# Latent, keys and values of a decoder layer: column halves, row halves, and a bias put into the banks first

## Chip, cores and metric

The kernel runs on 8 cores of one Trainium2 chip (trn2), one sequence of the batch on each core; the cores exchange nothing. The metric is the device time of the slowest core in microseconds. The median of the runs shown here is 144.08 us.

## What is computed

A decoder layer in three parts, each followed by a residual sum and a layer norm. Only the first, linear attention over a low-rank latent, is touched:

```python
q = (x @ Wq + bq)
kv = ((x @ Wd + bd) @ Wu + bu)          # Wd: 256 x 64, Wu: 64 x 512
k, v = kv[..., :DH], kv[..., DH:]       # per head, 16 heads of 16
q = elu(q) + 1;  k = elu(k) + 1
context = einsum('bthd,bthe->bhde', k, v)
out = einsum('bthd,bhde->bthe', q, context) / (q . sum_t k + 1e-6)
x = layernorm(x + out @ Wo + bo)
x = layernorm(x + cross_attention(x, ctx))
x = layernorm(x + mixture_ffn(x))       # 4 experts, top 2, low-rank parts
```

Per core there are 512 tokens (T) of 256 features (D); the latent has 64 (RL). All of this part is float32.

## The kernel before

The kernel is written by hand, engine by engine: every engine has one fixed list of instructions, and they meet at semaphores. The work around the change is the head of each list.

*Loads.* SyncE issues `xT` in two chunks of 128 features (256 KB each), then `w_u` (line 370, 130 KB), waits for the second chunk of `w_dq` (line 371; ScalarE issued it, 160 KB each, and `cols` behind it) and then issues eleven more loads, `ctxT` first. `w_u` holds 65 rows: the 64 of `Wu` and, below, the bias `bu`.

*TensorE* (from line 1062): nine warm-up products on zeros (`keep_warm`, 128x128 by 512 columns in bfloat16, the result is never read), the first half of the latent product (64 x 512, contraction over the first 128 features, into bank 0, line 1069), six more warm-up products, the second half, the q projection of features 0 to 127 into bank 5 (line 1070), four products `lat` x `w_u` of 65 rows for the four chunks of 128 tokens into banks 1 to 4 (line 1075), and the q projection of features 128 to 255 into bank 6. The row of ones in `lat` (line 736) multiplies the bias row. In the trace each float32 product stands as two records. Then the context products follow (line 1084), which wait for all four `k_ready` and `v_copied`.

*ScalarE* (from line 608): adds `bd` to the latent and moves it to SBUF (line 610), then `q_parts(0)` (`Relu` and `Exp` of q with bias), then for each of the four token chunks `k_parts` (`Relu` and `Exp` of the keys, lines 605 and 606), then `q_parts(1)`.

*VectorE* (from line 768): `q_sum(0)`, which makes elu(q)+1 as min(exp, 1) + relu, then for each chunk `v_copy` (the values out of the bank into `kv`, line 755) and `k_sum` (line 759), then `ctx_mask(0)` (lines 776 and 777), `q_sum(1)`, `ctx_mask(1)`. `v_copy` waits for the `Exp` of the same bank, so that ScalarE and VectorE never read one bank at once.

*GpSimd* makes constants, clears `KS` and adds a bias row to `x` when that has landed (line 462).

What comes later, line by line, is unchanged: the output projection and first layer norm to about 30 us, the cross attention, whose start is marked by the first row maximum on VectorE (line 830), and the feed-forward from about 105 us.

Of the kernel before, what the change touches and what calls it, by code (L numbers as in the profile page):

```python
# [13 lines left out]
P = 128  # L14
# [55 lines left out]
def decoder_layer(nc, d):  # L70
    T, D = d["x"].shape
    E, R = d["ffn_A"].shape[:2]
    F = d["ffn_WiT"].shape[1]
    RL = d["attn_Wu"].shape[0] - 1
    NT, C, FC = T // P, D // P, F // P
# [16 lines left out]
    def chunk(m):  # L92
        return slice(m * P, (m + 1) * P)
# [5 lines left out]
    with ExitStack() as ctx:  # L99
# [3 lines left out]
        def sem(name):  # L103
            return ctx.enter_context(nc.semaphore(name))
# [48 lines left out]
        with ExitStack() as early:  # L153
            def sb_early(name, shape, dt=F32):
                return early.enter_context(nc.sbuf_tensor(name, shape, dt))

            w_dq = sb_early("w_dq", [P, C, RL + D])
            w_d, w_q = w_dq[:, :, 0:RL], w_dq[:, :, RL:RL + D]
            w_u = sb_early("w_u", [RL + 1, 2 * D])
            w_o = sb_early("w_o", [P, C, D])  # L160
            w_q2 = sb_early("w_q2", [P, C, D])
            w_k2 = sb_early("w_k2", [P, C, D])
            w_v2 = sb_early("w_v2", [P, C, D])
            x = sb_early("x", [P, NT, D])
            xT = sb_early("xT", [P, C, T])
            x1T = xT
            ctxT = sb_early("ctxT", [P, C, T])
            qT = sb_early("qT", [P, C, T])
            qexp = sb_early("qexp", [P, C, T])
            qf = qexp  # L170
            lat = sb_early("lat", [RL + 1, T])
            q2 = qT
            kexp = sb_early("kexp", [P, NT, D])
            
            kv = sb_early("kv", [P, NT, KV])
            ctxbd = sb_early("ctxbd", [P, C, P + HL])
            zden = sb_early("zden", [P, NT, C, HL])
            pick = [sb_early(f"pick{i}", [P, GH, ROWS], BF16) for i in range(NSPLIT)]
            kf = sb_early("kf", [P, C, T])
            q_part = [sb_early(f"q_part{i}", [P, C, T], BF16) for i in range(NSPLIT)]  # L180
            k_part = [sb_early(f"k_part{i}", [P, C, T], BF16) for i in range(NSPLIT)]
# [35 lines left out]
        cols_in = sem("cols_in")  # L217
        rows_in = sem("rows_in")
        w_u_in = sem("w_u_in")
        x_in = sem("x_in")  # L220
# [73 lines left out]
        HT = GH // 2 * NT  # L294
        CTX_BANK = (7, 5)
        K_BANK = (0, 4)
        V_BANK = (2, OB)
        HALF_BANK = (6, 7, 5)
# [62 lines left out]
        def _(sp):  # L361
            def load(dst, src, signal):
                sp.dma_start(dst, src).then_inc(signal, 16)
# [3 lines left out]

            for c in range(C):
                load(xT[:, c, :], xT_v[:, c, :], xT_in[c])
            load(w_u[:, :], d["attn_Wu"], w_u_in)  # L370
# [212 lines left out]
        def _(act):  # L583
# [18 lines left out]

            def k_parts(j, bank):
                act.wait_ge(kv_done, j + 1)
                nc.scalar.activation(kv[:, j, 0:D], ps[:, bank, 0:D], ACT.Relu)
                nc.scalar.activation(kexp[:, j, :], ps[:, bank, 0:D], ACT.Exp).then_inc(k_exp, 1)

            act.wait_ge(cols_in, 16)
            act.wait_ge(lat_done, 1)
            nc.scalar.activation(lat[0:RL, :], ps[0:RL, 0, :], ACT.Identity, bias=b_d[0:RL, :]).then_inc(lat_ready, 1)  # L610
            q_parts(0, 5)
            for j in range(NT):
                k_parts(j, 1 + j)
            q_parts(1, 6)
# [119 lines left out]
        def _(dve):  # L734
            nc.vector.memset(warm[:, :], 0.0).then_inc(warm_ready, 1)  # L735
            nc.vector.memset(lat[RL:RL + 1, :], 1.0)
            nc.vector.memset(kv[:, :, D:KV].rearrange("p j (c a) -> p j c a", c=C)[:, :, :, P:P + 1], 1.0)\
# [14 lines left out]

            def v_copy(j, bank):
                dve.wait_ge(k_exp, j + 1)
                nc.vector.tensor_copy(kv[:, j, D:KV].rearrange("p (c a) -> p c a", c=C)[:, :, 0:P],
                                      ps[:, bank, D:2 * D].rearrange("p (c a) -> p c a", c=C)).then_inc(v_copied, 1)

            def k_sum(j):
                nc.vector.scalar_tensor_tensor(kv[:, j, 0:D], kexp[:, j, :], 1.0, kv[:, j, 0:D], ALU.min, ALU.add)\
                    .then_inc(k_ready, 1)  # L760
# [5 lines left out]


            q_sum(0)
            for j in range(NT):
                v_copy(j, 1 + j)  # L770
                k_sum(j)

# [261 lines left out]
        def _(pe):  # L1034
# [29 lines left out]
            for c in range(C):  # L1064
                if c:
                    keep_warm(7, 6)
                pe.wait_ge(w_dq_in[c], 16)
                pe.wait_ge(xT_in[c], 16)
                project_half(0, w_d, xT, slice(0, RL), c, lat_done, RL)
            project(5, w_q, xT, chunk(0), q_done)  # L1070
            pe.wait_ge(w_u_in, 16)
            pe.wait_ge(lat_ready, 1)
            pe.wait_ge(setup_dve, 1)
            for j in range(NT):
                nc.tensor.matmul(ps[:, 1 + j, :], lat[:, chunk(j)], w_u[:, :], start=True, stop=True).then_inc(kv_done, 1)  # L1075
            project(6, w_q, xT, chunk(1), q_done)
# [432 lines left out]
```

## Time and profile before

| | us |
|---|---|
| median of 3 runs (144.0 to 144.29) | 144.08 |
| the profiled execution, slowest core | 143.97 |
| its span, first to last instruction, core 4 | 141.8 |
| spans of the eight cores | 140.5 to 141.8 |
| TensorE busy | 128.2 (90%) |
| VectorE busy | 99.2 (70%) |
| ScalarE busy | 73.0 (51%) |
| GpSimd busy | 64.3 (45%) |

All times below are counted from the first instruction of a core. A view of the chain shows the work that ended last, followed back from the end; a view in order of time shows each instruction or run of like instructions of one engine, with the idle time before it in brackets and what ended it.

### The profile page before, as it was taken

The numbers are of one execution on the slowest core, as the hardware profiler recorded it, in microseconds if no ns is written. First come the engines' busy times: TensorE is split into PE (matmuls) and PEld (weight loads), VectorE is DVE, ScalarE is ACT, GpSimd is POOL, SyncE is SP. The second block draws the span as 40 slices with busy tenths as digits, with TensorE's granted clock in tenths as the row PEclk, the third lists the DMA queues.
The fourth block names the chain that finished last, engine by engine and source line by source line (L and its number), as shares of the span: only waits on it lengthen the run. The fifth ranks groups of instructions, "written<-read, shape, count | busy, mean of one in ns | idle before, by whom it ended". The sixth has DMA issues, their size and how long they took to land.

```text
span 141.8 us, 2171 instructions; the slowest of 8 cores (140.5 to 141.8 us)
## 1 busy us (share of the span) xinstructions
PE 128.2 (90%) x748; PEld 68.9 (49%) x748; DVE 99.2 (70%) x229; ACT 73.0 (51%) x110; POOL 64.3 (45%) x103
## 2 busy tenths in 40 slices
PE   6999999988899999999999999999979989999900
PEld 2234676755436433322332223326549954799900
DVE  2004576976898998989898974582843939999782
ACT  3017604163267789797779776844073026663030
POOL 6899491544709624256570600000245001999230
PEclk9999999999999999999999999999999999999996
DMA  4549940232232321992000000000000000000003
GB/s 123 156 145 227 299 136 0 74 106 82 96 111 99 107 103 27 295 306 34 0 5 0 0 0 0 5 0 0 0 0 5 2 0 0 0 5 0 0 0 148
DMA packets 8968, 9.55 MB, mean 67 GB/s; under 512 B 2237, under 2 KB 7613, under 8 KB 8958
## 3 DMA queue, kind: packets, MB, share of 16 engines
q1 hardware_dynamic: 8526, 9.09, 21.4%
q10 hardware_dynamic: 432, 0.33, 1.0%
q8 instruction: 6, 0.10, 0.3%
q14 instruction: 4, 0.03, 0.1%
HBM read 5.94 MB, written 0.52 MB: 46 GB/s over the span
## 4 chain that ended last, share of the span: by engine, by line
PE 70%; DVE 18%; ACT 5%; issue 3%; POOL 2%; POOLq 1%; DVEq 0%
PE ps L1232 10%; PE ps L1191 8%; PE ps L1363 8%; PE ps L1220 8%; DVE nm L830 7%; PE ps L1385 7%; PE ps L1059 5%; PE ps L1038 3%; PE ps L1044 2%; PE ps L1075 2%; DVE stats L742 2%; PE ps L1126 2%; PE ps L1256 2%; PE ps L1132 2%; PE ps L1375 2%
## 5 line engine op out<-in xcount | busy, mean ns | idle before, releaser
L830 DVE TENSOR_REDUCE nm<-ps 128x1 f32<-128x512 f32 x64 | 40.7, 685 | 5.1 <-PE ps L1191 5.1
L679 ACT ACTIVATE prob<-ps 128x1024 f32<-128x1024 f32 x32 | 32.1, 1022 | 8.8 <-PE ps L1220 8.3
L1191 PE MATMUL ps<-KS,QS 96*128 96x512 bf16 x64 | 21.9, 381 | 1.9 <-ACT QS L596 1.0
L1220 PE MATMUL ps<-QS,KS 99*128 99x512 bf16 x64 | 18.8, 380 | 0.0
L574 POOL TENSOR_TENSOR hid_part<-prob,hid_part 128x512 fp32r<-128x512 f32 x7 | 11.9, 1737 | 11.5 <-ACT hid_part L596 11.5
L1232 PE MATMUL ps<-prob,V 128*32 128x512 f32 x128 | 16.8, 604 | 0.0
L1191 PEld LDWEIGHTS ps<-KS,QS 96*128 96x128 bf16 x64 | 6.1, 96 | 18.3 <-DVE nm L830 12.0
L468 POOL TENSOR_TENSOR rstd<-vareps,half 128x2 f32<-128x2 f32 x4 | 2.8, 695 | 26.0 <-DVE vareps L748 25.9
L1385 PE MATMUL ps<-w_out_part,hid_part 128*128 128x256 f32 x96 | 12.5, 289 | 0.0
L1363 PE MATMUL ps<-x2T_part,w_i_part 128*128 128x256 f32 (+1 forms) x72 | 12.5, 327 | 0.0
L1385 PEld LDWEIGHTS ps<-w_out_part,hid_part 128*128 128x128 f32 x96 | 12.0, 189 | 0.3
L596 ACT ACTIVATE QS<-ps 3x512 bf16<-3x512 bf16 (+1 forms) x18 | 10.6, 587 | 2.7 <-PE ps L1155 1.8
L1059 PE MATMUL ps<-warm 128*128 128x512 bf16 x32 | 10.1, 450 | 1.2 <-DVE warm L735 1.2
L1363 PEld LDWEIGHTS ps<-x2T_part,w_i_part 128*128 128x128 f32 x72 | 10.2, 190 | 1.2 <-issue 0.2
L764 DVE SCALAR_TENSOR_TENSOR qT<-qexp,qT 128x512 f32<-128x512 f32 x2 | 1.4, 685 | 10.6 <-ACT qexp L601 10.6
L1220 PEld LDWEIGHTS ps<-QS,KS 99*128 99x128 bf16 x64 | 5.6, 98 | 6.2 <-issue 2.6
L1010 DVE TENSOR_TENSOR prob<-prob,O 128x512 f32<-128x512 f32 x8 | 7.8, 972 | 0.3
L526 POOL CAST nm_part<-nm 128x8 bf16<-128x8 f32 x6 | 1.1, 191 | 14.3 <-DVE nm L830 14.3
L596 ACT ACTIVATE hid_part<-prob 128x512 fp32r<-128x512 f32 x7 | 4.4, 633 | 4.9 <-PE ps L1385 3.1
L458 POOL MEMSET KS<- 3x8192 bf16 x1 | 6.9, 6919 | 0.1
L596 ACT ACTIVATE attT<-ps 128x512 f32<-128x512 f32 (+1 forms) x6 | 2.9, 490 | 7.3 <-PE ps L1104 5.5
L1059 PEld LDWEIGHTS ps<-warm 128*128 128x128 bf16 x32 | 3.4, 111 | 6.4 <-issue 3.2
(192 smaller groups left out, 212.0 us busy)
## 6 DMA issues: line engine op xcount, KB each, us to landing
KS<-k_part SPq DMA_DIRECT2D x24, 64.0 KB, 2.6
QS<-q_part SPq DMA_DIRECT2D x18, 64.0 KB, 2.6
w_i<-in_ffn_WiT SPq DMA_DIRECT2D x1, 1024.0 KB, 6.8
w_out<-in_ffn_WoT SPq DMA_DIRECT2D x1, 1024.0 KB, 10.3
xT<-in_xT SPq DMA_DIRECT2D x2, 256.0 KB, 4.4
ctxT<-in_ctxT SPq DMA_DIRECT2D x1, 512.0 KB, 4.9
x<-in_x SPq DMA_DIRECT2D x1, 512.0 KB, 8.3
out<-x SPq DMA_DIRECT2D x2, 256.0 KB, 2.1
```

The source lines that it names most:

```text
L458: step(nc.gpsimd.memset(KS[ROWS:MROWS, :, :], 1.0))
L574: nc.gpsimd.tensor_tensor(hid_part[1][:, f % HID, :], hid[:, f, :], hid_part[0][:, f % HID, :].bitcast(F32), ALU.subtract).then_inc(hid_lo, 1)
L596: return nc.scalar.activation(dst, src, ACT.Copy)
L679: nc.scalar.activation(prob[:, u % PROBS, 2 * i:2 * i + 2, :], ps[:, SC[p % 2]:SC[p % 2] + 2, :], ACT.Exp, scale=SCALE).then_inc(exp_done, 1)
L830: nc.vector.reduce_max(nm[:, g % 2, t, j:j + 1], ps[:, RING_BANK["max", n], :], AX_X, negate=True)\
L1010: nc.vector.tensor_tensor(hid[:, f, :], hid[:, f, :], t2[:, f % 2, :], ALU.add).then_inc(h_ready, 1)
L1059: nc.tensor.matmul(ps[:, bank, :], warm[:, 0:P], warm[:, :], start=True, stop=True)
L1191: nc.tensor.matmul(ps[:, bank, :], QS[0:ROWS, slot(g, j), chunk(t)], KS[0:ROWS, slot(g, j), :], start=True, stop=True).then_inc(mx_done, 1)
L1220: last = nc.tensor.matmul(ps[:, SC[p % 2] + a, :], KS[0:MROWS, head, chunk(kt)], QS[0:MROWS, head, :], start=True, stop=True)
L1232: last = nc.tensor.matmul(ps[32 * j:32 * j + 32, VALUE_BANK[g], :], V[:, kt, GH * g + j, :], prob[:, u % PROBS, j, :], start=(kt == 0), st ...
L1363: nc.tensor.matmul(ps[:, f % Z, ts], w_i_part[w][:, c * F + f * P:c * F + (f + 1) * P], x2T_part[a][:, c, ts], start=(n == 0 and c == 0 an ...
L1385: last = nc.tensor.matmul(ps[:, Z + j // 2, (j % 2) * D:(j % 2 + 1) * D], hid_part[a][:, f % HID, chunk(j)], w_out_part[w][:, f * D:(f + 1 ...
```

## The change

The latent is kept as two column halves, one above the other: `lat` is 128 x 256, rows 0 to 63 for tokens 0 to 255 and rows 64 to 127 for tokens 256 to 511. Each half of the latent product becomes two products of 256 columns, the second into partitions 64 to 127 of bank 0. `w_u` is stored twice, above and below, without the bias row (128 x 512). The key/value products take 64 rows each, from the upper or lower half, in the order of chunks 0, 2, 1, 3. The bias `bu` is a load of its own, one row in each of partitions 0, 32, 64 and 96, between the two loads of `xT`. Four products of one row (`ones` x `b_u`) put it into banks 1 to 4 between the two halves of the latent product, beside one warm-up product before and three after, in place of six. The key/value products then add to what is in the banks.

On ScalarE all `k_parts` go ahead of `q_parts(0)`. On VectorE the value copies of chunks 2 and 3 wait for the product only and run ahead of ScalarE's work on that bank (ScalarE waits for them), those of chunks 0 and 1 wait for `Exp` as before; `q_sum(0)` goes behind the keys. The second context product uses bank 0 in place of bank 5.

```diff
-            w_u = sb_early("w_u", [RL + 1, 2 * D])
+            w_u = sb_early("w_u", [2 * RL, 2 * D])
+            b_u = sb_early("b_u", [P, 2 * D])
+            ones = sb_early("ones", [P, P])
-            lat = sb_early("lat", [RL + 1, T])
+            lat = sb_early("lat", [2 * RL, T // 2])
-        CTX_BANK = (7, 5)
+        CTX_BANK = (7, 0)
+        KV_ORDER = (0, 2, 1, 3)
...
-            for c in range(C):
-                load(xT[:, c, :], xT_v[:, c, :], xT_in[c])
+            load(xT[:, 0, :], xT_v[:, 0, :], xT_in[0])
+            load(b_u[0:P:P // 4, :], d["attn_bu"], b_u_in)
+            load(xT[:, 1, :], xT_v[:, 1, :], xT_in[1])
...
-            def k_parts(j, bank):
-                act.wait_ge(kv_done, j + 1)
-                nc.scalar.activation(kv[:, j, 0:D], ps[:, bank, 0:D], ACT.Relu)
-                nc.scalar.activation(kexp[:, j, :], ps[:, bank, 0:D], ACT.Exp).then_inc(k_exp, 1)
+            def k_parts(n, j):
+                act.wait_ge(kv_done, n + 1)
+                if n % 2:
+                    act.wait_ge(v_copied, n)
+                nc.scalar.activation(kv[:, j, 0:D], ps[:, 1 + j, 0:D], ACT.Relu)
+                nc.scalar.activation(kexp[:, j, :], ps[:, 1 + j, 0:D], ACT.Exp).then_inc(k_exp, 1)
...
-            nc.scalar.activation(lat[0:RL, :], ps[0:RL, 0, :], ACT.Identity, bias=b_d[0:RL, :]).then_inc(lat_ready, 1)
+            nc.scalar.activation(lat[:, :], ps[:, 0, 0:T // 2], ACT.Identity, bias=b_d[:, :]).then_inc(lat_ready, 1)
+            for n, j in enumerate(KV_ORDER):
+                k_parts(n, j)
             q_parts(0, 5)
-            for j in range(NT):
-                k_parts(j, 1 + j)
             q_parts(1, 6)
...
-            nc.vector.memset(lat[RL:RL + 1, :], 1.0)
+            nc.vector.memset(ones[:, :], 1.0).then_inc(ones_ready, 1)
...
-            def v_copy(j, bank):
-                dve.wait_ge(k_exp, j + 1)
+            def v_copy(n, j, bank):
+                if n % 2:
+                    dve.wait_ge(kv_done, n + 1)
+                else:
+                    dve.wait_ge(k_exp, n + 1)
...
-            def k_sum(j):
+            def k_sum(n, j):
+                dve.wait_ge(k_exp, n + 1)
...
+            v_copy(1, 2, 3)
+            v_copy(0, 0, 1)
+            k_sum(0, 0)
+            v_copy(3, 3, 4)
+            k_sum(1, 2)
+            v_copy(2, 1, 2)
+            k_sum(2, 1)
+            k_sum(3, 3)
             q_sum(0)
-            for j in range(NT):
-                v_copy(j, 1 + j)
-                k_sum(j)
...
             for c in range(C):
                 if c:
-                    keep_warm(7, 6)
+                    keep_warm(7, 1)
+                    pe.wait_ge(b_u_in, 16)
+                    pe.wait_ge(ones_ready, 1)
+                    for j in range(NT):
+                        row = slice(32 * j, 32 * j + 1)
+                        nc.tensor.matmul(ps[:, 1 + j, :], ones[row, :], b_u[row, :], start=True, stop=False)
+                    keep_warm(7, 3)
                 pe.wait_ge(w_dq_in[c], 16)
                 pe.wait_ge(xT_in[c], 16)
-                project_half(0, w_d, xT, slice(0, RL), c, lat_done, RL)
+                for h in range(2):
+                    last = nc.tensor.matmul(ps[h * RL:(h + 1) * RL, 0, tokens(0)], w_d[:, c, :], xT[:, c, tokens(h)],
+                                            start=(c == 0), stop=(c == C - 1), skip_group_check=True)
+                if c == C - 1:
+                    last.then_inc(lat_done, 1)
             project(5, w_q, xT, chunk(0), q_done)
...
-            for j in range(NT):
-                nc.tensor.matmul(ps[:, 1 + j, :], lat[:, chunk(j)], w_u[:, :], start=True, stop=True).then_inc(kv_done, 1)
+            for j in KV_ORDER:
+                half_rows = slice(j // 2 * RL, (j // 2 + 1) * RL)
+                nc.tensor.matmul(ps[:, 1 + j, :], lat[half_rows, chunk(j % 2)], w_u[half_rows, :], start=False,
+                                 stop=True).then_inc(kv_done, 1)
             project(6, w_q, xT, chunk(1), q_done)
```

## Rows read from the trace of the kernel before

**Rows 1.** The page, chain that ended last: shares of the span by engine.

```profile
PE 70%; DVE 18%; ACT 5%; issue 3%; POOL 2%; POOLq 1%; DVEq 0%
```

**Rows 2.** Spans and granted TensorE clock of the cores.

```profile
core 1: 141.6 us, clock 0.994
core 2: 140.5 us, clock 0.988
...
core 4: 141.8 us, clock 0.992
```

**Rows 3.** Chain that ended last, core 4: start us, us, engine, line, records.

```profile
1.25 4.02 PE ps L1059 x9
5.27 1.60 PE ps L1044 x2
6.88 1.40 PE ps L1059 x6
8.28 1.00 PE ps L1044 x2
9.28 1.91 PE ps L1038 x4
11.19 3.44 PE ps L1075 x8
14.63 1.72 PE ps L1038 x4
```

**Rows 4.** In order of time, weight loads of TensorE, core 4: start, us, what.

```profile
16.17 1.86 PEld L1084 LDWEIGHTS ps<-kv 128*128 128x128 f32 x16 [0.65 <-DVE kv L759]
```

**Rows 5.** In order of time, ScalarE and VectorE, core 4.

```profile
14.66 0.38 ACT L605 ACTIVATE kv<-ps 128x256 f32<-128x256 f32 x1 [0.20 <-PE ps L1075]
14.95 0.38 ACT L606 ACTIVATE kexp<-ps 128x256 f32<-128x256 f32 x1
16.38 0.69 ACT L600 ACTIVATE qT<-ps,cols 128x512 f32<-128x512 f32 x1 [1.06 <-PE ps L1038]
16.97 0.68 ACT L601 ACTIVATE qexp<-ps,cols 128x512 f32<-128x512 f32 x1
...
13.14 0.42 DVE L755 COPY kv<-ps 128x256 f32<-128x256 f32 x1
...
15.36 0.42 DVE L755 COPY kv<-ps 128x256 f32<-128x256 f32 x1
15.70 0.42 DVE L759 SCALAR_TENSOR_TENSOR kv<-kexp,kv 128x256 f32<-128x256 f32 x1
17.44 0.29 DVE L776 TENSOR_TENSOR ctxbd<-ps,blockmask 128x128 f32<-128x128 f32 x1 [1.33 <-PE ps L1084]
17.65 0.61 DVE L777 TENSOR_SCALAR ctxbd<-blockmask,ps 128x8 f32<-128x8 f32 x1
```

**Rows 6.** In order of time, VectorE: cores 1 (two rows), 2 and 4.

```profile
17.79 0.23 DVE L777 TENSOR_SCALAR ctxbd<-blockmask,ps 128x8 f32<-128x8 f32 x1
...
36.21 1.29 DVE L830 TENSOR_REDUCE nm<-ps 128x1 f32<-128x512 f32 x2 [0.46 <-PE ps L1191]
...
35.08 2.48 DVE L830 TENSOR_REDUCE nm<-ps 128x1 f32<-128x512 f32 x4 [0.46 <-PE ps L1191]
...
36.46 0.69 DVE L830 TENSOR_REDUCE nm<-ps 128x1 f32<-128x512 f32 x1 [0.46 <-PE ps L1191]
```

**Rows 7.** Chain that ended last, core 4: the first values products, in column strips.

```profile
55.08 1.00 PE ps L1232 x8
```

**Rows 8.** SyncE in order of time, then landing of the `xT` and `cols` loads.

```profile
6.93 0.40 SPq L363 DMA_DIRECT2D ctxT<-in_ctxT  x1
...
DMA to landing us min/median/max: 3.4/4.4/5.4
...
DMA to landing us min/median/max: 5.8/5.8/5.8
```

**Rows 9.** GpSimd in order of time, core 4.

```profile
16.83 2.62 POOL L462 TENSOR_TENSOR x<-x,rows 128x256 f32<-128x256 f32 x3 [1.96 <-DMA x<-in_x]
```

More of the change, by code:

```diff
@@ L73, in decoder_layer @@
     F = d["ffn_WiT"].shape[1]
-    RL = d["attn_Wu"].shape[0] - 1
+    RL = d["attn_Wu"].shape[0] // 2
     NT, C, FC = T // P, D // P, F // P
@@ L218, in decoder_layer @@
         rows_in = sem("rows_in")
+        b_u_in, ones_ready = sem("b_u_in"), sem("ones_ready")
         w_u_in = sem("w_u_in")
@@ L1485 @@
         "attn_Wdq": np.concatenate([a["attn_Wd"], a["attn_Wq"]], 1),
-        "attn_Wu": np.concatenate([kv(a["attn_Wu"]), kv(a["attn_bu"])[None]]), "attn_Wo": a["attn_Wo"],
+        "attn_Wu": np.tile(kv(a["attn_Wu"]), (2, 1)), "attn_bu": np.tile(kv(a["attn_bu"]), (4, 1)), "attn_Wo": a["attn_Wo"],
         "cols": np.concatenate([col(a["attn_bq"]), col(by_feature(a["xattn_bq"])), col(by_feature(a["xattn_bk"])),
-                                col(np.pad(a["attn_bd"], (0, P - len(a["attn_bd"]))))], 1),
+                                col(np.tile(a["attn_bd"], 2))], 1),
         "rows": np.concatenate([a["attn_bo"], a["xattn_bv"], a["xattn_bo"], np.tile(a["ffn_bg"], a["x"].shape[1] // P)]),
```

## Prediction

> **What bounds the kernel now.** The page first: 70% of the chain that ended last is TensorE's [rows 1]. Then the cores: their spans differ by 1.3 us, and the slowest one sets the time [rows 2]. Then the chain from the start to 17 us, the part that the diff touches [rows 3]: every piece in it is TensorE, one behind the other, up to the context products. A two-pass float32 product of 512 columns takes 0.86 us at 2.4 GHz (the four `w_u` products: 3.44 us, eight passes of 0.43). The nine warm-up products took 4.02 us and the next six 1.40 us, so the engine ran at 1.2 GHz until some point inside the first latent product, and at 2.4 GHz after. I read the level from these durations. The context products then wait for the last `k_sum` on VectorE [rows 4, 5]: it ends at 16.12, the load of `kv` starts at 16.17. But VectorE is itself held by the products here: ScalarE sits idle 0.20 us ahead of its last `Relu` of the keys until a product is done [rows 5].
>
> Does time won before 17 us reach the end? The first row maximum starts at 36.46, 36.21 and 35.08 us on cores 4, 1 and 2, and their spans are 141.8, 141.6 and 140.5 [rows 2, 6]: from there to the end it is 105.4 us on all three. Core 2 is 1.4 us early and still finds all its weights loaded. So what the front gains, the end gains, down to core 2's lead at least.
>
> **The change, step by step, on core 4.** *First latent product.* The two halves go to columns 0 to 63 and 64 to 127 of the array, so I let them run side by side. The row for that is the values product: four float32 products of 512 columns in four column strips take 1.00 us together [rows 7], not 3.44. A half product of 256 columns is 0.43 us at 2.4 GHz, 0.86 at 1.2. The load ahead of it starts as before, when the warm-up products end at about 5.2 [rows 3], and the halves end at 6.12 at 1.2 GHz, where the whole product ended at 6.87. *Changing shape.* The second latent product took 1.00 for 0.86 and the q product behind it 1.91 for 1.72 [rows 3]: 0.14 and 0.19 for each change. I book about 0.1 for the load that waits and 0.05 to 0.1 for the slow first pass. The diff goes from four such changes to eight ahead of the context products (bias rows and back, key/value halves and back). The rule against this change in the Trainium skill is the one in "TensorEngine Tiling (Array Packing)", section Key Properties: changing the tiling mode, not just the tile, drains the engine. The two rows agree, and by it as by them four more changes cost 0.4 to 0.8 us.
>
> *Warm-up product, bias, three warm-up products.* 6.12 plus 0.13 for the change, 0.3 for one warm-up product (0.45 or 0.23 by the clock [rows 3]), 0.1 for the change: the bias products start at 6.66. They have one row each, in row strips 0, 32, 64 and 96, and go to four banks. No trace of before has two row strips at once. Bounds: 0.86 us if the four run as the column strips do, 3.44 us if one after another. I take 0.91, since the packed column strips are the nearest row. "TensorE: Matmul & The Clock Gate" in the Trainium skill, section Measured speedup vs the span model, gives 3.07 times for four row strips; by that the four would take 1.12 us and the sum would lose 0.2. Then 0.1, three warm-up products (0.66), 0.1 and the first pass: the second latent product starts at 8.49 instead of 8.28 [rows 3]. It takes 0.58 with its change, not 1.00: q starts at 9.07 instead of 9.28.
>
> *What arrives.* The loads for the second product landed at about 6.7 (`xT`) and 6.93 (`w_dq`, where SyncE's wait ends) [rows 8], so 1.5 us are spare. The bias load is issued where the second `xT` was, at 1.26, and moves that and `w_u` back by one issue (0.45). `w_u` grows from 130 to 256 KB; the loads before `ctxT` are 0.96 MB and took 6.1 us from the first issue to the last landing, so 126 KB more is up to 0.8 us for what lies behind, `ctxT` and the ten loads after it too. Core 2's lead of 1.4 us shows room for that and for the 0.7 gained. `b_u` itself should land between the first `xT` (4.2) and the second (6.7); it is wanted at 6.56. Cost nothing, at most 0.2 on this core. `cols`, third in its queue, took 5.8 us [rows 8]: a bias load that slow lands at 7.0 and costs 0.5.
>
> *Latent to SBUF.* ScalarE's copy halves to 256 columns, 0.38 us as the key parts [rows 5]; it hides under the q products (1.8 us) either way, and without that cover would cost its whole length.
>
> *q, keys and values.* q needs 1.91 as before and ends at 10.98; after the change to row halves the first pair of `w_u` products starts at 11.08 (before 11.19). If row halves run in pairs, the first pair is done at about 11.95 and the second at 12.8; before, the four ended at 12.05, 12.9, 13.8 and 14.6. In sequence they would take 3.44 again. The second q projection follows and ends at 14.7 (before 16.35 [rows 3]).
>
> *ScalarE and VectorE.* This is the next limit. `Relu` of keys 0 starts 0.1 to 0.2 after its product, at 12.1, and the value copy that waits for its `Exp` starts 0.70 later (14.66 to 15.36 [rows 5]), at 12.8. Until then VectorE has done only the one value copy ahead. Seven operations are left, `v_copy(0)` to `k_sum(3, 3)`, at 0.366 us from start to start (13.14 to 15.70 in seven steps [rows 5]; 0.34 where none waits): the last starts at 15.0 and ends at 15.42. `k_parts(3, 3)` on ScalarE waits for the third value copy, at 14.0, and its `Exp` is seen at 14.76, so it doesn't bind. Context products: 15.46 instead of 16.17, a gain of 0.7. TensorE stands still for some 0.7 us before that.
>
> *q behind the keys.* ScalarE does `q_parts(0)` from 14.55 and the second from 15.73 (0.69 and 0.68, started 0.59 apart [rows 5]). `q_sum(0)` runs at 15.9 to 16.6 and is just ahead of `ctx_mask(0)`, which waits for the context (1.27 us after their start [rows 5]) until 16.73. Booked at nothing; if ScalarE is 0.2 late, VectorE is too.
>
> *GpSimd.* On core 4 the 8-column `ctxbd` operation took 0.61 us while GpSimd added the bias to `x` (from 16.83) [rows 5, 9]; on core 1 it took 0.23 [rows 6]. With this VectorE work 0.7 earlier and `x` landing up to 0.8 later, some cores lose that stall and others catch one. Worth from +0.4 to -0.3 on a core, and nothing on the slowest of eight.
>
> **The sum.** The second latent product starts 0.21 later and takes 0.42 less, and the change to row halves takes 0.1 back: 0.1 gained at the first `w_u` product. The other 0.6 is from the pairs, after which VectorE and no longer TensorE sets the start of the context products. Together 0.7 us. The profiled run took 143.97 for a span of 141.8, 0.11 under the median of the runs; 143.97 - 0.7 = 143.3. Its own range: bias at 1.12 and one more change of shape at its dearer price (0.19) leave 0.35; VectorE at 0.34 and the stall gone on the late cores give 1.1. So 142.8 to 143.7.
>
> **The rivals.** *A: the strips eat it.* Concurrency is only partial, weight loads of the strips go one after another, or the bias lands late: gain 0.3 or less, 143.7 to 144.2. For it: eight changes of shape, none seen between row strips. *B, slower: row strips run one after another.* Place: bias 3.44 for 0.91, +2.5; and four `w_u` products in sequence, with the last two value copies and key sums behind them, +0.9. 143.3 + 3.4 = 146.7. With the pairs intact, a bias group of 1.6 us eats the gain and one of 1.9 makes the kernel slower. Against it: the column strips pack fully [rows 7]. *C, slower: the clock.* The late cores still run at 1.2 GHz at 6.1 us, and what follows there is now other work with a wait in it. Should the engine stay at 1.2 GHz until the q products, bias, fill and second latent product take 2.0 us more: 143.3 + 2.0 = 145.3, half of that if only some of it is hit. Against it: on core 4 the rise falls at 6.4 to 6.7 (the first product's 1.60 is 0.1 short of 1.71), before the bias products. *D: the gain is lost downstream* behind a load or a queue: 144.0. Against it: core 2.
>
> **How the numbers follow.** Forecast 0.60 (142.8 to 143.7), A 0.17, B 0.08, C 0.09, D 0.03, better than 142.8 0.03. The predicted time is the forecast's, 143.3. For 8 in 10 the range goes from 142.8 to 144.4, which takes in A, D and the mild end of C and leaves out B and the hard end of C. About 0.2% (0.29 us) is what a measurement can tell: faster means below 143.8. Faster: the forecast, 0.03 and a little of A: 0.65. Same: most of A, D: 0.17. Slower: B, C: 0.18.
>
> **What would show it.** Right: the values-like packing in the bias group (about 0.9 us for four) and two pairs of 0.86 for `w_u`; the second latent product at 8.5; `kv` loads at 15.4 to 15.5 released by VectorE; first row maximum 0.7 us earlier on each core, and 105.4 us from there to the end. Wrong: a bias group over 1.2 us, a wait for the DMA of `b_u`, warm-up products of 0.43 us after 7 us, a wait of VectorE for `q_exp` ahead of `ctx_mask`, or `ctxbd` operations of 0.6 us on more cores.

## The result and the profile after

The changed kernel takes 143.54 us (median, 143.25 to 143.59) against 144.08: a ratio of 0.996 with a 95% interval of 0.9944 to 0.9976. It is faster by 0.54 us (0.35 to 0.81 by the interval), where 0.7 was forecast. The profiled execution took 143.59 us with a span of 141.4. The medians here and below are of all executions; the ratios leave out those in which the cores of one die ran slower throughout or which lie over 1.5% above the kernel's fastest.

The spans, slowest, next to slowest and fastest core (before: [rows 2]):

```profile
core 2: 140.0 us, clock 0.990
...
core 5: 141.2 us, clock 0.991
...
core 7: 141.4 us, clock 0.984
```

The chain that ended last, on core 7, from 5 to 16 us (start us, us, engine, line; to be held against [rows 3]):

```profile
5.27 1.05 PE ps L1092 x4
6.32 0.54 PE ps L1075
6.86 1.21 PE ps L1087 x8
8.07 0.75 PE ps L1075 x3
8.82 0.58 PE ps L1092 x4
9.41 1.91 PE ps L1054 x4
11.32 1.11 PE ps L1102 x4
...
14.86 1.21 DVE kv L770 x2
```

L1092 is now the latent product, L1075 a warm-up product, L1087 the bias, L1054 the q product, L1102 keys and values, L770 `k_sum`. The four bias products take 1.21 us together, the pair of key/value products 1.11 with its change of shape. The rest is no longer TensorE: the chain goes over to ScalarE and VectorE at 12.4 us and stays on VectorE until the context products. Its last link is odd: two `k_sum` in 1.21 us, or 1.28 in the view in order of time below, where they take 0.75 on the other seven cores.

The instructions around it in order of time: VectorE on cores 7 and 3, GpSimd on core 7, then the weight loads of the context products on core 7 and on core 3 (before: [rows 4, 5, 9]).

```profile
14.78 1.28 DVE L770 SCALAR_TENSOR_TENSOR kv<-kexp,kv 128x256 f32<-128x256 f32 x2
...
14.66 0.75 DVE L770 SCALAR_TENSOR_TENSOR kv<-kexp,kv 128x256 f32<-128x256 f32 x2
...
14.95 2.83 POOL L467 TENSOR_TENSOR x<-x,rows 128x256 f32<-128x256 f32 x3
...
16.11 1.86 PEld L1112 LDWEIGHTS ps<-kv 128*128 128x128 f32 x16 [1.79 <-DVE kv L770]
...
15.47 0.63 PEld L1112 LDWEIGHTS ps<-kv 128*128 128x128 f32 x5 [1.26 <-DVE kv L770]
```

Core 3 starts its context products at 15.47. Core 7, whose first key/value product was only 0.11 us later, starts them at 16.11: GpSimd began to add the bias row to `x` at 14.95, the moment its long clearing of `KS` was over, and the last `k_sum` stood still until that add was done. The Trainium skill, "SBUF — State Buffer", section Who interferes with whom, says that a VectorE instruction with two SBUF inputs contends with a GpSimd instruction that reads SBUF. The trace agrees: `k_sum` has two such inputs, and it took 0.95 us instead of 0.42 beside the add. The stall did not come on top of an undisturbed kernel before, though: there core 4 took 20.28 us from its context products to its first row maximum and core 7 now takes 19.90, the rest being 19.87 to 20.41 before and 20.00 to 20.58 now. The experiments below give 19.8 us for that stretch when GpSimd keeps away. So on the latest core the adds took about 0.5 us before and 0.65 now (0.53 and 0.12).

First row maximum on cores 7, 2 and 5 (before: [rows 6]):

```profile
36.01 1.29 DVE L846 TENSOR_REDUCE nm<-ps 128x1 f32<-128x512 f32 x2 [0.46 <-PE ps L1219]
...
34.57 3.08 DVE L846 TENSOR_REDUCE nm<-ps 128x1 f32<-128x512 f32 x5 [0.46 <-PE ps L1219]
...
35.84 1.29 DVE L846 TENSOR_REDUCE nm<-ps 128x1 f32<-128x512 f32 x2 [0.46 <-PE ps L1219]
```

From there to the end it is 105.4 us, as before. Over the eight cores of these two executions this point moved from 35.93 to 35.20 on average, 0.73 us; the latest core's moved from 36.46 to 36.01, 0.45. The average gained what was forecast. The latest core, which sets the time, gained less here.

### The profile page after: what moved, and what is told of

Read it like the earlier page. It is cut to its first block, busy times and chain, and to the rows that moved or that the text cites. A ratio compares the mean times of both kernels' runs of the same rounds, so it can differ in the third digit from the quotient of the medians.

```text
span 141.4 us, 2195 instructions; the slowest of 8 cores (140.0 to 141.4 us)
## 1 busy us (share of the span) xinstructions
PE 127.1 (90%) x758; PEld 68.3 (48%) x758; DVE 99.4 (70%) x229; ACT 72.6 (51%) x110; POOL 65.1 (46%) x103
## 4 chain that ended last, share of the span: by engine, by line
PE 68%; DVE 19%; ACT 5%; issue 3%; POOL 2%; POOLq 1%; DVEq 0%
PE ps L1260 10%; PE ps L1219 8%; PE ps L1391 8%; PE ps L1248 8%; DVE nm L846 7%; PE ps L1413 7%; PE ps L1075 5%; DVE stats L749 2%; PE ps L1154 2%; PE ps L1284 2%; PE ps L1160 2%; PE ps L1403 2%; POOL rstd L473 1%; PE ps L1112 1%; PE ps L1397 1%
## 5 line engine op out<-in xcount | busy, mean ns | idle before, releaser
L1413 PE MATMUL ps<-w_out_part,hid_part 128*128 128x256 f32 x96 | 12.5, 289 | 0.0
L1391 PE MATMUL ps<-x2T_part,w_i_part 128*128 128x256 f32 (+1 forms) x72 | 12.5, 327 | 0.0
L1075 PE MATMUL ps<-warm 128*128 128x512 bf16 x30 | 10.1, 463 | 1.2 <-DVE warm L742 1.2
L765 DVE COPY kv<-ps 128x256 f32<-128x256 f32 x4 | 1.7, 422 | 11.3 <-PE ps L1102 11.1
L1075 PEld LDWEIGHTS ps<-warm 128*128 128x128 bf16 x30 | 3.2, 111 | 6.3 <-issue 3.4
```

The lines of the kernel that those rows point to most:

```text
L1075: nc.tensor.matmul(ps[:, bank, :], warm[:, 0:P], warm[:, :], start=True, stop=True)
L1391: nc.tensor.matmul(ps[:, f % Z, ts], w_i_part[w][:, c * F + f * P:c * F + (f + 1) * P], x2T_part[a][:, c, ts], start=(n == 0 and c == 0 an ...
L1413: last = nc.tensor.matmul(ps[:, Z + j // 2, (j % 2) * D:(j % 2 + 1) * D], hid_part[a][:, f % HID, chunk(j)], w_out_part[w][:, f * D:(f + 1 ...
```

## Experiments

All times are medians; where several kernels are compared, the ratio to the kernel before on the same chip is used, as that kernel itself took 143.93 to 144.26 us there.

**Which part carries the gain: the order alone, the products alone.** The order of ScalarE and VectorE without the new products (VectorE's part; ScalarE's order and waits change as in the full change):

```diff
-            q_sum(0)
-            for j in range(NT):
-                v_copy(j, 1 + j)
-                k_sum(j)
+            v_copy(1, 2)
+            v_copy(0, 1)
+            k_sum(0)
+            v_copy(3, 4)
+            k_sum(1)
+            v_copy(2, 3)
+            k_sum(2)
+            k_sum(3)
+            q_sum(0)
```

> The kernel before, with the order of ScalarE and VectorE alone taken from the change (keys first, values of chunks 1 and 3 ahead, q behind; second context in bank 0). The products stay four of 65 rows in sequence. Theory 1, the gain needs the products in pairs: the value copy of chunk 3 now waits for the last product (14.6 us) with three VectorE operations behind it, so the last k_sum starts at about 16.2 instead of 15.7 and the time is 0.2 to 0.5 over the kernel before: 144.3 to 144.6. Theory 2, the order on VectorE is itself the gain: time 143.4 to 143.8.

Measured 144.65 us, ratio 1.0026 (1.0009 to 1.0043): slower. VectorE on core 0:

```profile
12.91 0.76 DVE L760 COPY kv<-ps 128x256 f32<-128x256 f32 x2 [10.96 <-PE ps L1086]
13.59 0.42 DVE L765 SCALAR_TENSOR_TENSOR kv<-kexp,kv 128x256 f32<-128x256 f32 x1
14.63 0.42 DVE L760 COPY kv<-ps 128x256 f32<-128x256 f32 x1 [0.63 <-PE ps L1086]
```

The value copy of chunk 3 waits 0.63 us for the last product of the sequence, and four operations queue behind it. From the first key/value product to the context products it is 5.45 us on seven cores, against 5.15 before. Theory 1 holds (0.26% is 0.4 us, of 0.2 to 0.5 expected).

And the products without the order:

```diff
-            for n, j in enumerate(KV_ORDER):
-                k_parts(n, j)
             q_parts(0, 5)
+            for n, j in enumerate(KV_ORDER):
+                k_parts(n, j)
...
+            q_sum(0)
+            for n, j in enumerate(KV_ORDER):
+                v_copy(n, j, 1 + j)
+                k_sum(n, j)
```

> The changed kernel with ScalarE and VectorE in the order of before (q first, each value copy behind its Exp): only the products, halves and bias are changed. Theory 1, with the pairs done early VectorE sets the start of the context products, and eight operations of 0.35 us now begin after q's Relu and Exp: last k_sum 0.4 to 0.5 us later than in the changed kernel on a core without a GpSimd stall, time 143.8 to 144.1, most of the gain gone. Theory 2, the products alone carry the gain (TensorE ends its part 1.2 us earlier): time 143.5.

Measured 144.12, ratio 0.9991 (0.9974 to 1.0008): nothing gained. VectorE on core 3, first and last key operation, and the load of the context products:

```profile
12.68 0.69 DVE L770 SCALAR_TENSOR_TENSOR qT<-qexp,qT 128x512 f32<-128x512 f32 x1 [11.33 <-ACT qexp L606]
13.29 0.42 DVE L760 COPY kv<-ps 128x256 f32<-128x256 f32 x1
...
15.63 0.42 DVE L765 SCALAR_TENSOR_TENSOR kv<-kexp,kv 128x256 f32<-128x256 f32 x1
...
16.09 1.08 PEld L1102 LDWEIGHTS ps<-kv 128*128 128x128 f32 x9 [1.74 <-DVE kv L765]
```

No weight load starts for 1.74 us ahead of the context products; eight operations at 0.334 us begin only after q's. From the first key/value product to the context products it is 4.82 us on the four cores where GpSimd's adds don't hold `k_sum`, and 5.02 to 5.30 on the four where they do, against 5.15 before and 4.33 with both parts. So in this stage the products alone do gain up to 0.33 us, but it does not show in the time, where the later second latent product (8.2 to 8.9 us, against 7.1 to 8.4 before) stands against it. Neither half is worth anything alone, and together they give 0.4%: the products free VectorE from TensorE, the order frees it from q.

**What holds the latest core: GpSimd.**

```diff
             pool.wait_ge(rows_in, 16)
+            pool.wait_ge(ctx_ready, C)
             add_bias(x, x, bo_row, xb_ready)
```

> The changed kernel, and GpSimd starts adding the bias to x only once the two masked contexts are there (about 18 us instead of 14.95 to 16 us). Theory 1, the latest cores lose up to 0.5 us because a GpSimd add that begins right after its long clearing of KS (14.87) holds up the last k_sum or q_sum on VectorE (on core 7: two k_sum in 1.28 us instead of 0.75): the latest core's first row maximum comes 0.3 to 0.5 us earlier, kv loads follow the last k_sum by one fixed distance on all eight cores, time 143.1 to 143.3. Theory 2, the latest core is late only because TensorE's front is late (bias, changes of shape): time unchanged, 143.5, and the latest core's first row maximum stays near 36.0. If the adds, now later, become what the first residual sum waits for (about 24 us), the time rises instead.

Measured 143.26, ratio 0.9934 (0.9911 to 0.9957). GpSimd and VectorE of core 2, now the latest, and its load:

```profile
18.58 2.78 POOL L467 TENSOR_TENSOR x<-x,rows 128x256 f32<-128x256 f32 x4 [3.71 <-DVE ctxbd L794]
...
14.86 0.75 DVE L771 SCALAR_TENSOR_TENSOR kv<-kexp,kv 128x256 f32<-128x256 f32 x2
...
15.66 0.52 PEld L1113 LDWEIGHTS ps<-kv 128*128 128x128 f32 x4 [1.26 <-DVE kv L771]
```

All eight cores now take 4.33 us from the first key/value load to the context load (in the changed kernel core 7 took 4.86, the rest 4.33), and from there to the first row maximum all take 19.8 us (19.9 to 20.6 in the changed kernel). The latest first row maximum comes at 35.46 instead of 36.01. The mechanism is shown in the trace; of the times, the ratio is 0.26% lower with intervals that overlap. The same wait in the kernel before:

```diff
             pool.wait_ge(rows_in, 16)
+            pool.wait_ge(ctx_ready, C)
             add_bias(x, x, bo_row, xb_ready)
```

> The kernel before, only with GpSimd's adds after the masked contexts. There they began at 16.1 to 17 us and met the ctxbd operation (0.61 us on core 4 instead of 0.23). Theory 1, the stall counts in both kernels, but less before: 0.2 to 0.3 us on the cores that had it, time 143.8 to 144.0, and all cores take the same time from kv load to first row maximum. Theory 2, the stall was made by the change alone: time 144.1.

Measured 143.71 against 144.26, ratio 0.997 (0.9957 to 0.9983). The adds cost the kernel before 0.4 us too, among others through the `ctxbd` operations of [rows 5]: from the context products to the first row maximum it is now 19.8 us on all eight cores. Theory 1, a little over its price. All of the change's own gain can be had beside it: 0.9934 against 0.997 is 0.52 us, as good as the 0.54 with the adds early in both kernels. So, as far as ratios with these intervals can tell, the adds cost both kernels about the same, and nothing points to them as what keeps the gain under the forecast.

**What arrives: the order of the loads.** In the changed kernel SyncE's queue on core 7, and the landing of the two `xT` loads there (before: [rows 8]):

```profile
1.25 0.69 SPq L367 DMA_DIRECT2D b_u<-in_attn_bu  x1
...
2.00 0.40 SPq L367 DMA_DIRECT2D xT<-in_xT  x1
...
4.84 0.39 SPq L367 DMA_DIRECT2D ctxT<-in_ctxT  x1
...
DMA to landing us min/median/max: 3.3/4.9/6.4
```

The second `xT` is issued at 2.00 and lands at 8.4 instead of 6.7, while the second `w_dq`, from ScalarE's queue, lands at 4.84 instead of 6.93. `ctxT`, which waits for that, is issued at 4.45 to 5.71 on the eight cores, against 6.72 to 7.51 before. The second `xT` lands at 7.8 to 8.4 on four cores and at 6.4 to 6.7 on the other four (before, 6.5 to 7.3). TensorE waited for it on core 5 ("0.28 <-DMA xT") and on core 0 (0.19); on core 0 it had waited 0.16 us for the bias as well. The bias load behind `xT`:

```diff
-            load(b_u[0:P:P // 4, :], d["attn_bu"], b_u_in)
             load(xT[:, 1, :], xT_v[:, 1, :], xT_in[1])
+            load(b_u[0:P:P // 4, :], d["attn_bu"], b_u_in)
```

> The changed kernel with the bias load issued behind the second xT instead of ahead of it. Theory 1, the bias load's issue (0.69 us on SyncE) moved the second xT from 1.26 to 2.0, let the second w_dq pass it (SyncE goes on to ctxT at 4.5 to 5.2 instead of 6.9) and so made xT land at 8.2 to 8.4 on three cores and x land 2 us earlier, which brings GpSimd's adds onto the keys: here the second w_dq lands at 6.5 to 7 again, ctxT is issued then, no core waits for xT, x lands at 16.5 or later and no k_sum is held up. TensorE waits for the bias instead where that lands after 6.7. Time 143.2 to 143.6. Theory 2, the order of these two loads decides nothing: ctxT still issued near 5 us, and the time as the changed kernel's, 143.5.

Measured 147.31, ratio 1.0241 (1.0196 to 1.0287), far outside both theories. The order of arrivals did turn back as theory 1 says (`ctxT` issued at 6.1 to 7.0, both `xT` landed within 4.6 to 5.5 us of issue). But on core 5 the bias landed at 7.25, and what then happened is in its windows (us, busy TensorE, weight loads, VectorE, ScalarE, GpSimd, granted clock, DMA share, GB/s):

```profile
6.10:7.29 1.19, 0.32 (x1) 0.02 (x1) 0.00 (x0) 0.00 (x0) 1.00 (x4) 1.00 0.53 190
7.29:8.40 1.11, 1.10 (x9) 0.35 (x10) 0.00 (x0) 0.00 (x0) 1.05 (x2) 1.00 0.00 0
8.40:9.10 0.70, 0.70 (x7) 0.17 (x3) 0.00 (x0) 0.00 (x0) 0.70 (x1) 1.00 0.58 97
9.10:10.10 1.00, 1.00 (x5) 0.29 (x4) 0.00 (x0) 0.00 (x0) 1.00 (x1) 0.52 0.79 162
10.10:13.20 3.10, 3.10 (x6) 1.18 (x4) 0.00 (x0) 0.47 (x1) 3.10 (x1) 0.60 0.87 237
```

TensorE waited 0.9 us, ran the one-row products, and from 9.1 us the granted clock is 0.5, that is 1.2 GHz, until about 12.5. Cores 2, 5 and 6, which waited 0.74 to 0.98 us for the bias, fell; core 3, which waited 0.51, did not. And a second cost came in. Core 5 was so late that GpSimd's adds met its key sums (GpSimd, then VectorE):

```profile
16.68 3.60 POOL L467 TENSOR_TENSOR x<-x,rows 128x256 f32<-128x256 f32 x4 [1.82 <-DMA x<-in_x]
...
16.78 1.79 DVE L770 SCALAR_TENSOR_TENSOR kv<-kexp,kv 128x256 f32<-128x256 f32 x2
```

Core 1 kept its clock, and its second latent product started 0.17 us before core 5's, yet its first row maximum comes at 35.77 against 38.40. Of these 2.6 us, 1.6 is half-speed work on the latent and q products and 1.0 the two key sums (1.79 for 0.75). A late bias costs its wait, the half-speed work behind it and, here, a stall that the delay brought on.

The other way to undo the crowding, `ctxT` held back:

```diff
             sp.wait_ge(w_dq_in[C - 1], 16)
+            sp.wait_ge(xT_in[C - 1], 16)
             load(ctxT[:, :, :], c_v, ctxT_in)
```

> The changed kernel, with SyncE waiting for the second xT as well as the second w_dq before it issues ctxT. Theory 1, xT lands at 8.2 to 8.4 on some cores because ctxT, issued at 4.5 to 5.2, shares the transfer with it, and x lands early for the same reason: here xT lands by 7.4 on all cores, no core's TensorE waits for it, x lands later and GpSimd's adds miss the last k_sum. Time 143.2 to 143.5 (0 to 0.3 under the changed kernel; the latest core's TensorE front is as before). Theory 2, xT is late for its own late issue at 2.0 us: it still lands at 8 us and over on some cores, time 143.5.

Measured 143.24, ratio 0.9958 (0.9934 to 0.9983), as the changed kernel (0.996). The second `xT` still landed at 8.2 us on core 0 and 8.0 on core 7, and `ctxT` was issued only behind it. So it isn't `ctxT` that makes `xT` late; theory 2 on that point. The rest went as theory 1 says: GpSimd's adds began at 15.0 to 20.5 us instead of 14.95 to 16.6, no `k_sum` was held on any core and none waited for `xT`. That this left the ratio where it was is one more sign that the held `k_sum` does not explain the missing part of the gain. Why the second wave of loads takes 4 us on one core and 6 on another stays open.

**Rival B and the clock.** The bias products all in one row strip:

```diff
-                        row = slice(32 * j, 32 * j + 1)
+                        row = slice(0, 1)
```

> The changed kernel with all four one-row bias products taken from row strip 0 (partition 0), so that none can run beside another. Theory 1, in the changed kernel they run together only because each has its own strip (1.05 us for four, starts 7 ns apart): here 3.4 to 3.6 us, everything behind 2.4 us later on every core, 105.4 us from the first row maximum to the end as before, time 145.7 to 146.1. Theory 2, a product of one row is cheap by itself, strip or not: 1.1 us, time 143.5.

Measured 148.92, ratio 1.033 (1.0299 to 1.0361): the direction of theory 1 and 3 us over its number. The chain and the windows of core 2, and between them the group on core 7, where the clock was still 1.00:

```profile
6.10 4.82 PE ps L1087 x8
10.91 1.39 PE ps L1075 x3
12.31 1.05 PE ps L1092 x4
```

```profile
6.12 3.70 PE L1087 MATMUL ps<-b_u,ones 1*128 1x512 f32 x8
```

```profile
7.00:8.50 1.50, 1.50 (x5) 0.76 (x4) 0.00 (x0) 0.00 (x0) 1.44 (x2) 0.97 1.03 344
8.50:10.00 1.50, 1.50 (x3) 0.33 (x1) 0.00 (x0) 0.00 (x0) 1.50 (x1) 0.50 1.08 385
10.00:12.00 2.00, 2.00 (x5) 0.28 (x3) 0.00 (x0) 0.00 (x0) 2.00 (x1) 0.50 1.01 282
```

TensorE was busy all through, with products of one row, and was taken down to 1.2 GHz all the same, on all eight cores (mean clock 0.96 to 0.98). Is it the row, or the delay? Four products of full rows on zeros, of the same length, in their place (the bias is then missing from the result):

```diff
-                        row = slice(32 * j, 32 * j + 1)
-                        nc.tensor.matmul(ps[:, 1 + j, :], ones[row, :], b_u[row, :], start=True, stop=False)
+                        nc.tensor.matmul(ps[:, 1 + j, :], ones[:, :], zero, start=True, stop=False)
```

> The changed kernel with the four bias products of one row replaced by four products of 128 rows and 128 columns on zeros, 512 columns long, into the same banks (the key and value bias is missing from the result). As with all four in one row strip they take 3.4 us in sequence. With one strip the granted clock fell to 0.5 from about 8.5 us on and the time was 148.9. Theory 1, the clock fell there because the engine did one-row products for so long: with full rows the clock stays at 1.00, everything is 2.4 us behind the changed kernel and the time is 145.7 to 146.2. Theory 2, the fall has to do with the later order of waits (or the four banks), not with the rows: clock 0.5 here too, time over 148.

Measured 146.83, ratio 1.0181 (1.0146 to 1.0216). The group in the chain, GpSimd's adds and the last two key sums in order of time, and a window, all of core 2:

```profile
7.35 3.43 PE ps L1088 x8
...
16.66 3.33 POOL L468 TENSOR_TENSOR x<-x,rows 128x256 f32<-128x256 f32 x4 [1.77 <-DMA x<-in_x]
...
17.93 1.48 DVE L772 SCALAR_TENSOR_TENSOR kv<-kexp,kv 128x256 f32<-128x256 f32 x2
```

```profile
10.00:12.00 2.00, 2.00 (x10) 0.55 (x8) 0.00 (x0) 0.00 (x0) 2.00 (x1) 1.00 1.13 288
```

The clock stays at 1.00: theory 1, 0.6 us over its upper number. That surplus is again GpSimd: 2.6 us later, every core's key sums fall on the adds (1.48 for two instead of 0.75), and from the first key/value product to the context products it is 5.3 to 5.7 us instead of 4.33. Four products in sequence take 3.43 us with full rows, and about as long with one row where the clock holds (3.70 in the view in order of time, where the full rows have 3.64 and the packed group 1.14), so in the changed kernel they do run side by side. And the fall goes with the one-row products in sequence, not with the delay; the values changed too, to zeros, and the two are not told apart.

**The price of the bias group, and of the warm-up products.** Without the bias products (so the bias is missing from the result), the GpSimd wait kept:

```diff
-                    for j in range(NT):
-                        row = slice(32 * j, 32 * j + 1)
-                        nc.tensor.matmul(ps[:, 1 + j, :], ones[row, :], b_u[row, :], start=True, stop=False)
                     keep_warm(7, 3)
...
-                nc.tensor.matmul(ps[:, 1 + j, :], lat[half_rows, chunk(j % 2)], w_u[half_rows, :], start=False,
+                nc.tensor.matmul(ps[:, 1 + j, :], lat[half_rows, chunk(j % 2)], w_u[half_rows, :], start=True,
```

> The kernel with the late GpSimd adds, the four bias products left out (the load and its wait stay, and the key and value bias is missing from the result). It measures what the bias group and its two changes of shape cost. Theory 1, TensorE's own work sets the start of the second latent product: 1.2 us earlier, bounded by xT's landing at 6.6 to 8.4 us, so 0.4 to 1.0 on the latest core, time 142.3 to 142.9. Theory 2, arrival binds on all late cores: no core's second product starts before 8.2 and the time stays at 143.1 to 143.3.

Measured 142.62, ratio 0.9883 (0.9863 to 0.9904), against 0.9934 with them: the group costs 0.7 us. The latest second latent product is the one that waited for `xT`, at 8.18, and two cores have it at 8.10 and 8.12 for the same reason; the others start at 6.8 to 7.8. Between the theories, nearer the first. Two of the cores stood 1.19 and 1.27 us waiting for `xT` and kept their clock, so a wait of that length does not by itself bring the clock down.

One warm-up product behind the bias, the GpSimd wait kept:

```diff
-                    keep_warm(7, 3)
+                    keep_warm(7, 1)
```

> The kernel with the late GpSimd adds, and one warm-up product behind the bias products instead of three (0.43 us less on TensorE). Theory 1, on the late cores the warm-up products stand on the path and the inputs are there: second latent product 0.43 us earlier where xT has landed, on cores where it lands at 8.2 to 8.4 only 0.1 to 0.4; time 142.9 to 143.1 against 143.26. Theory 2, arrival of xT sets that start already: time unchanged at 143.2 to 143.3, TensorE waits for the DMA of xT on most cores. Theory 3, with less work ahead the engine falls to 1.2 GHz (granted clock 0.5) on some core as with the bias load third: time over 144.

Measured 142.85, ratio 0.99 (0.9878 to 0.9921), the lowest of the kernels that compute the whole layer, though its interval overlaps that of the kernel with three (0.9934). But the profiled execution took 144.28: its core 0 waited for `xT` until 8.18 and paid with the clock.

```profile
2.00 6.18 DMA xT<-in_xT
...
9.14 3.40 PE ps L1055 x4
```

```profile
7.00:8.50 1.50, 0.76 (x7) 0.31 (x5) 0.00 (x0) 0.00 (x0) 1.44 (x2) 1.00 0.96 357
8.50:10.00 1.50, 1.50 (x5) 0.52 (x3) 0.00 (x0) 0.47 (x1) 1.50 (x1) 0.56 1.13 324
10.00:12.00 2.00, 2.00 (x4) 0.68 (x2) 0.00 (x0) 0.00 (x0) 2.00 (x1) 0.50 1.04 149
```

So theory 1 for most executions and theory 3 for some. Two attempts to keep the gain and lose the risk, by holding `ctxT` back, GpSimd's wait kept: with one warm-up product,

> All three together: GpSimd's adds late, one warm-up product behind the bias, ctxT issued only after the second xT. With one warm-up product alone the median was 142.85, but in the profiled run core 0 waited for xT until 8.18 and then ran at a granted clock of 0.5 for 3.5 us. Theory 1, that wait goes and with it the fall: no core under clock 0.98, time 142.4 to 142.8, and no run near 144. Theory 2, the wait stays or the fall comes without it: time as with one warm-up product or above.

143.56, ratio 0.9961 (0.9933 to 0.9989), executions from 142.38 to 144.77, core 2 of the profiled one at a clock of 0.50 from 8.5 us; and with none,

```diff
+            sp.wait_ge(xT_in[C - 1], 16)
...
-                    keep_warm(7, 3)
```

> The same with no warm-up product behind the bias products. Theory 1, TensorE's own work still sets the start on the late cores: another 0.3 us less on them (0.22 and a change of shape), time 142.1 to 142.5. Theory 2, xT's landing sets it now: 142.5 to 142.8. Theory 3, the one-row products and the wait that follows bring the clock down on some cores: time over 144.

median 144.54, ratio 0.9984 (0.9951 to 1.0018), which is 143.7 us. Cores 0 and 2 are at 0.5 from about 7.5 us on, while they still wait for `xT`, and their first row maximum comes at 37.7 against 33.8 to 34.5 on the others. Theory 2 for the first. For the second the fall of theory 3 came, and 7 of 12 executions are over 144, but by the ratio the time is below it. The fewer warm-up products, the longer TensorE stands until `xT` lands, and the more often the clock falls. Executions with a core whose mean granted clock is between 0.95 and 0.98 are none of 5 of the changed kernel, 2 of 8 with GpSimd's wait and 1 of 12 with `ctxT` held back, all three with three warm-up products; 2 of 7, and 9 of 12 with `ctxT` held back, with one; at least 10 of 12 with none; and none of 69 of the kernel before. So holding `ctxT` back did not lower the risk.

## Why the prediction came out as it did

Its sum was 0.7 us, the measured gain 0.54, with 0.7 inside the interval, and the average core's 0.73. Part of this closeness is luck: on core 7 TensorE and VectorE together were 0.65 us later at the context products than worked out (16.11 against 15.46), and the stretch behind them was 0.38 shorter than on core 4 before (19.90 against 20.28), which the sum had at nothing. Two terms of its range are also summed loosely: bias and one change of shape (0.21 and 0.19) leave 0.3 and not 0.35, and VectorE at 0.34 with the stall gone (0.16 and 0.38) gives 1.2 and not 1.1. The steps:

- *First latent product*: right. Its end lets the next load start at 6.25 on core 7, as worked out (6.12 + 0.13).
- *Bias products*: the pack is real, the price a little low. On core 1 it is 1.08 us from its load at 6.21 to the next at 7.29, against the 0.91 taken. On core 7 it is 1.21, where by the durations the engine reached 2.4 GHz only inside the group (its eight loads took 0.45 us, core 1's 0.31). "TensorE: Matmul & The Clock Gate" in the Trainium skill, section Measured speedup vs the span model, has 3.07 times for four strips; here it is 3.43 / 1.08 = 3.2, so its number was the better of the two. The one warm-up product ahead took 0.54 instead of 0.3 for the same late clock. Second latent product at 8.82 in the chain instead of 8.49: 0.33 late on core 7. The forecast took the rise of core 4 in one execution for that of the latest core. This was a step that failed.
- *Keys, values, VectorE*: right to 0.1. From the first key/value load it is 4.33 us to the context load on seven cores; 4.4 was worked out (11.08 to 15.46), and TensorE stands idle there as said.
- *q behind the keys*: right where GpSimd kept away. VectorE did wait 0.61 us for q's `Exp` on core 3, one of the forecast's signs of being wrong, but `ctx_mask` began at 16.74, 1.27 behind the context products as before. On core 5 an add held `q_sum` for 1.23 us instead of 0.69, and `ctx_mask` came 0.4 later.
- *What arrives*: wrong. It was booked at nothing, with 1.5 us to spare and everything behind `w_u` up to 0.8 later. The issue of the bias load takes 0.69 us, not 0.45; the second `xT` lands at up to 8.4; `w_dq` passes it, and `ctxT` is issued about 2 us earlier, not later. On core 5 it cost 0.35 us. It is also what let GpSimd start at 14.95: with the bias load third the adds began at 15.5 to 17.8, and with `ctxT` held back at 15.0 to 20.5.
- *GpSimd*: the place was named, the mechanism only in half. It held `k_sum`, which the forecast had not looked at, for 0.53 us on core 7, more than the 0.3 named for any core. "Nothing on the slowest of eight" came out near enough, but because two stalls of about 0.5 us stand against each other, one on core 4 before and one on core 7 now, not because there was none; with the adds late in both kernels the gain is 0.52 us, as with them early. What the forecast missed is that the stall is worth about 0.4 us to either kernel.
- *Rival A* had next to no part: the strips pack, and the bias was late on core 0 alone, by 0.16 us. *Rival B* (146.7) did not occur, and that full rows in sequence gave 146.83 is chance: B adds 2.5 for the bias and 0.9 for key/value products in sequence, while in that run the key/value products stayed in pairs and the rest is GpSimd's adds on the key sums. *Rival C* did not occur in the five executions of the changed kernel, but its neighbours lost the clock in another way than C says: the engine had reached 2.4 GHz and fell from it. With the bias late that gave 147.3, part of it GpSimd's stall, and with one-row products in sequence 148.9, against the 145.3 of C.

## What to carry to other kernels

Two edits that are each worth nothing (ratios 0.9991 and 1.0026) can be worth 0.4% together when each removes one of two limits that stand at the same time; price such a pair as a pair. The slowest of several cores is not the average core: a stall or a landing that varies from core to core can stand at its full price in the time, and has to be priced in the kernel before as well as in the changed one. Moving GpSimd's adds away gave 0.3% in one and 0.26% in the other. A kernel that is made later for an experiment can run into a stall that it had missed, so the whole difference is not the price of the edit. A filler product that seems to delay the path can be what covers a late load and holds the clock; take it out only where the load's latest landing is known.

## What was not expected

- TensorE busy without a gap, on products of one row in one strip, still fell to a granted clock of 0.50; the same 3.43 us of full-row products on zeros kept 1.00.
- Waits of 0.7 to 1.0 us for a bias load of 8 KB came to over 3 us in the time (ratio 1.024 to the kernel before): the wait, 1.6 us of half-speed work and 1.0 us of GpSimd's stall on core 5.
- Putting a small load ahead of a large one in one queue let a load of the other queue land 2 us earlier (4.84 against 6.93) and, on four of eight cores, the large one up to 1.7 later.
